# One-core frequency filter and 17x17 depthwise convolution: the filter slices' loads asked for earlier and in larger pieces, the residual's load later

**Trace summary.** One profiled execution on the slowest core, in us unless ns is written; L12 is line 12 of the kernel. 1 busy time (PEld: TensorE's weight loads), 2 busy tenths in 40 slices (PEclk: granted clock), 3 DMA queues, 4 the chain that ended last, 5 costly groups with the idle time before them and its releaser, 6 DMA issues.

```text
span 118.8 us, 4916 instructions
## 1 busy us (share of the span) xinstructions
PE 99.8 (84%) x2278; PEld 77.0 (65%) x2278; DVE 52.9 (45%) x137; ACT 37.1 (31%) x101; POOL 12.0 (10%) x8
## 2 busy tenths in 40 slices
PE   7989998999999999999899789889897888644410
PEld 7724757444499889898899679878797423243310
DVE  0000568777791016243799700000001987446781
ACT  2201224575795011101000300300301187678700
POOL 8995000000000000000000000000000000302000
PEclk9999999999999999999999999999999999965555
DMA  3999999950029999600006644510000000000674
GB/s 87 297 385 414 419 456 414 380 213 3 0 52 394 427 422 428 275 12 0 6 11 196 156 142 116 137 69 6 0 6 6 0 0 0 0 0 6 241 284 181
DMA packets 6116, 19.72 MB, mean 166 GB/s; under 512 B 816, under 2 KB 1488, under 8 KB 5072
## 3 DMA queue, kind: packets, MB, share of 16 engines
q1 hardware_dynamic: 5760, 19.26, 43.5%
q10 hardware_dynamic: 336, 0.16, 0.5%
HBM read 17.31 MB, written 2.10 MB: 163 GB/s over the span
## 4 chain that ended last, share of the span: by engine, by line
PE 69%; DVE 11%; issue 8%; DMA 4%; ACT 2%; SPq 1%; POOL 1%; POOLq 1%; DVEq 1%; ACTq 0%
PE ps L823 25%; PE ps L787 7%; PE ps L753 6%; PE ps L649 6%; PE ps L768 5%; PE ps L832 4%; DMA x<-x_pix 4%; PE ps L717 4%; PE ps L737 3%; PE ps L673 3%; DVE nat L627 3%; PE ps L659 2%; DVE xadd L558 2%; PE ps L854 1%; DVE st L562 1%
## 5 line engine op out<-in xcount | busy, mean ns | idle before, releaser
L823 PE MATMUL ps<-x,toep 64*64 64x112 f32 (+4 forms) x720 | 18.2, 255 | 2.5 <-issue 2.1
L823 PEld LDWEIGHTS ps<-x,toep 64*64 64x64 f32 x720 | 17.2, 132 | 3.5 <-issue 2.9
L823 PE MATMUL ps<-x,arena 64*64 64x112 f32 (+4 forms) x432 | 11.1, 255 | 1.4 <-issue 1.4
L823 PEld LDWEIGHTS ps<-x,arena 64*64 64x64 f32 x432 | 10.4, 132 | 2.0 <-issue 2.0
L340 POOL TENSOR_TENSOR gn<-gn,half 128x5 f32<-128x5 f32 (+1 forms) x2 | 2.0, 1014 | 95.4 <-DVE gn L587 95.4
L659 PE MATMUL ps<-const-float32-0.0 64*64 64x128 f32 x272 | 10.8, 316 | 0.8 <-PEq L932 0.8
L387 ACT COPY x<-ps 128x512 f32<-128x512 f32 x6 | 3.2, 589 | 25.8 <-PE ps L823 25.8
L659 PEld LDWEIGHTS ps<-const-float32-0.0 64*64 64x64 f32 x272 | 9.4, 160 | 2.3 <-issue 2.3
L551 DVE COPY x<-ps 128x384 f32<-128x384 f32 x1 | 0.6, 558 | 22.8 <-PE ps L823 22.8
L334 POOL MEMSET arena<- 128x11520 f32 x1 | 9.7, 9698 | 0.0
L832 PE MATMUL ps<-xadd,tail 128*128 128x512 f32 x16 | 7.9, 618 | 1.5 <-DVE xadd L558 1.2
(11 more groups left out here) (121 smaller groups left out, 124.5 us busy)
## 6 DMA issues: line engine op xcount, KB each, us to landing
toep<-w_toep SPq DMA_DIRECT2D x5, 1152.0 KB, 11.0
arena<-w_toep SPq DMA_DIRECT2D x8, 288.0 KB, 2.9
x<-x_pix SPq DMA_DIRECT2D x8, 256.0 KB, 5.2
xadd<-x_rows SPq DMA_DIRECT2D x1, 2048.0 KB, 15.0
out<-nat SPq DMA_DIRECT2D x8, 256.0 KB, 2.0
arena<-w_toep SPq DMA_DIRECT2D x1, 1152.0 KB, 13.5
nat<-x_turned SPq DMA_DIRECT2D x2, 512.0 KB, 7.5
toep<-c_ops SPq DMA_DIRECT2D x1, 1024.0 KB, 10.5
```

The lines of the kernel that those rows point to most:

```text
L823: last = mm(o.rearrange("p (b g) -> p b g", b=B)[:, :, g0:g1], taps(2 * t + j)[rows, 64 * (DELTA - d):64 * (DELTA - d) + 64], x1v[rows, 2 ...
```

**Starting point.**

| | before |
|---|---|
| device time, median of 3 runs | 120.74 us |
| lowest and highest | 118.36 and 121.36 us |
| the profiled execution's own time | 120.71 us |
| its span | 118.8 us |
| TensorE matmuls busy | 99.8 us (84%) |
| VectorE, ScalarE, GpSimd busy | 52.9, 37.1, 12.0 us |
| read from and written to HBM | 17.31 and 2.10 MB |

**Reference program.**

```python
# layer 0: a filter in the frequency domain, its kernel made from the data
xf = fftshift(fft2(x, norm='ortho'))
center = abs(xf).mean(channels)[middle 7x7]          # 49 numbers per image
kern = aniso_kernels(relu(center @ w1 + b1) @ w2 + b2)   # one 7x7 kernel per image
filt = conv7x7(xf.real, kern), conv7x7(xf.imag, kern)    # zero padded
x = ifft2(ifftshift(wr @ filt), norm='ortho').real + x   # wr mixes the channels; + x is the residual

# layer 1: a depthwise convolution and a gated block
y = depthwise_conv17x17(x, dw_w)
y = gelu(group_norm(pw_w @ y) * gamma + beta)
g = sigmoid(silu(mean(y) @ fc1_w.T + fc1_b) @ fc2_w.T + fc2_b)
return x + y * g
```

**Modification.** The three constants of the build go where the residual goes later, into `xadd`. So the rooms of the groups 0 to 3 are free from the start, and five groups are asked for at once, right behind the small constants of the tail. The residual is asked for when the build's last matmul is done (`built`). Group 5 waits for L737 as before. Groups 6 and 7 were asked for in eight pieces of 288 KB, one behind each of the convolution's first eight steps; now each is asked for whole, when the last filtered image is complete in PSUM (`u_psum` at four). No arithmetic changes.

```diff
--- before.py
+++ after.py
@@ -144,6 +144,7 @@
         x1 = sb("x1", [P, CH, B * GR])
         x1v = x1[:, :, :].rearrange("p c (b g) -> p c b g", b=B)
         xadd = sb("xadd", [P, 2, B, CH * (GR // 2)])
+        room = xadd[:, :, :, :].rearrange("p k b n -> p (k b n)")
         x1t = sb("x1t", [P, B, GR, N])
         arena = sb("arena", [P, 11776])
         toep1 = sb("toep1", [P, CH // 2 * TW])
@@ -152,9 +153,9 @@
         HOP1 = HOP0 + 2 * B * HOP_COLS[1]
         hop = [arena[:, 8192:HOP0].rearrange("p (b m n) -> p b m n", b=B, m=2),
                arena[:, HOP0:HOP1].rearrange("p (b m n) -> p b m n", b=B, m=2)]
-        opc_rows = toep1[:, 0:2048].rearrange("p (x n) -> p x n", x=XH)
-        proj = toep1[:, 2048:3072].rearrange("p (g q n) -> p g q n", g=GF, q=2)
-        mixc_rows = toep1[:, 3072:3072 + GRP // 2 * JY * COEF].rearrange("p (g n) -> p g n", g=GRP // 2)
+        opc_rows = room[:, 0:2048].rearrange("p (x n) -> p x n", x=XH)
+        proj = room[:, 2048:3072].rearrange("p (g q n) -> p g q n", g=GF, q=2)
+        mixc_rows = room[:, 3072:3072 + GRP // 2 * JY * COEF].rearrange("p (g n) -> p g n", g=GRP // 2)
         mixc = mixc_rows[0:TAPS2]
         taps1 = toep1[:, :].rearrange("p (c n) -> p c n", c=CH // 2)
         toep2 = sb("toep2", [P, TGROUP, TW])
@@ -309,20 +310,18 @@
             sp.dma_start(flat(proj), consts["project"]).then_inc(in_proj, 16)
             sp.dma_start(flat(mixc_rows), consts["mix"]).then_inc(in_mix, 16)
             sp.dma_start(flat(opc_rows), consts["ops"]).then_inc(in_ops, 16)
-            sp.dma_start(xadd[:, :, :, :], x_rows).then_inc(in_add, 16)
             for t, src in TAIL:
                 sp.dma_start(flat(t), src).then_inc(in_tail, 16)
             dram = weights["toep"]
-            sp.dma_start(tap_rooms[4], dram[4]).then_inc(t_in[4], 16)
+            for g in range(5):
+                sp.dma_start(tap_rooms[g], dram[g]).then_inc(t_in[g], 16)
             sp.wait_ge(built, len(BUILD))
-            for g in range(4):
-                sp.dma_start(tap_rooms[g], dram[g]).then_inc(t_in[g], 16)
+            sp.dma_start(xadd[:, :, :, :], x_rows).then_inc(in_add, 16)
             sp.wait_ge(h_psum, 2)
             sp.dma_start(tap_rooms[5], dram[5]).then_inc(t_in[5], 16)
-            for c in range(2 * TGROUP):
-                g, k = 6 + c // TGROUP, c % TGROUP
-                sp.wait_ge(ch_done, c + 1)
-                sp.dma_start(tap_rooms[g][:, k, :], dram[g][:, k, :]).then_inc(t_in[g], 16)
+            sp.wait_ge(u_psum, B4)
+            for g in (6, 7):
+                sp.dma_start(tap_rooms[g], dram[g]).then_inc(t_in[g], 16)
             for b in range(B):
                 sp.wait_ge(out_ready, b + 1)
                 sp.dma_start(out[b], y[:, b, :]).then_inc(out_done, 16)
@@ -810,7 +809,7 @@
                     pe.wait_ge(x1_ready, B4 + 1)
                 if 2 * t % TGROUP == 0:
                     group = 2 * t // TGROUP
-                    pe.wait_ge(t_in[group], 16 if group < 6 else 16 * TGROUP)
+                    pe.wait_ge(t_in[group], 16)
                 if t == STEPS_T - 1:
                     pe.wait_ge(dw_act, 2)
                 for d in SHIFTS:
```

**Predicted.** The prediction took TensorE to bound the kernel from the build to the convolution's end. To 120.7 us from before it added nothing and took nothing off, so 120.7 us was likeliest, range 118.6 to 121.8 us.

**Outcome.** Slower: a run takes 1.6% more time than it did.

The changed kernel took 121.42 us (median of 4 runs, 120.59 to 121.57), the kernel before 119.81 us (4 runs, 118.36 to 121.36; the fourth run joined the three of above): ratio 1.0156, 95% interval 1.0082 to 1.023. A longer comparison later gave 120.21 us (12 runs, 118.51 to 121.82) against 120.08 us (29 runs): ratio 1.0013, interval 0.996 to 1.0065. Ratios leave out every run that is more than 1.5% above the fastest of its own kernel; the medians beside them take all runs.

The account below looks back on a forecast made before the run.

Parts of the forecast that it names:

- 120.7 us, nothing added and nothing taken off: Whole kernel: the change leaves the earlier 120.7 us as the likeliest time; chance 0.81 of staying within 2%.
- The premise: Build to convolution's end: TensorE bounds the kernel and waits for no slices; its only load wait is 0.2 us, on input.
- at 8 and 9: TensorE's digits in the profile from the build to the end of the convolution, read as TensorE bounding the kernel there.
- the first wave: Loads at the start: 2.6 MB more, 6.3 us at 415 GB/s, ending near 33.1 us, before the next issue at 33.97.
- the residual lands near 41.4 us: Residual load of 2.1 MB: 34.0 + 7.4 = 41.4 us; VectorE's copy wants it at 41.45, harmless until 43.9 us.
- The strongest way to slower: Residual queues behind a late first wave, lands near 49.0 us and holds TensorE 5.1 us, for 125.8 us.
- groups 6 and 7 land near 64 us: Loads crossing the convolution's start: asked for near 55 us, 2.4 MB, landing near 64 us.
- from 79 us on: In the convolution: when TensorE was said to read groups 6 and 7, forecast to land near 64 us.
- The step that failed is the zero: Convolution's start: the burst of loads for groups 6 and 7 costs 0, within 0.5 us either way.
- The ground for the zero: Convolution's seven "issue" gaps, 3.6 us, come with 120 GB/s as without; L737 ran 128 matmuls in 4.17 us under 400 GB/s.

**Why the prediction missed the first comparison, and which of its steps was wrong.**

The outcome first. **The change makes no difference that can be measured: 12 runs of the changed kernel have a median of 120.21 us, 29 of the kernel before 120.08 us, ratio 1.0013 (0.996 to 1.0065).** The main cause is that the loads it moves were not waited for before and are not after: TensorE waits for no slice in either trace, and the only new wait, 4.4 us of VectorE for the residual, ends 0.8 us before TensorE needs VectorE's copy. A second effect exists, of the burst of groups 6 and 7 at the convolution's start, and was offset; by what is open (below).

The loss of 1.6% in the first comparison (121.42 against 119.81 us) did not repeat and came from four runs on each side. Two of the four of the kernel before took 118.36 and 118.88 us; of 52 later ones just one lay below 119.1 us. The changed kernel's four lay between 120.59 and 121.57 us, its next twelve between 118.51 and 121.82 us. The interval of 1.0082 to 1.023 was too narrow for that spread. What made those particular runs long or short stays open: the profiled pair of that comparison, 120.59 and 120.71 us, has no loss to be explained.

Point by point:

- "120.7 us, nothing added and nothing taken off": by the first comparison this missed, since its interval excluded no change, though the median of 121.42 us lay inside the range of 118.6 to 121.8 us and the loss within the 2% that had most of the chance. The forecast took its spread from three runs. In the long comparison the kernels lie 0.1% apart, at 120.2 and 120.1 us. That the total fits there is partly luck: one of its terms was wrong, and something not foreseen made up for it.
- The premise, that nothing waits for the slices and the change removes nothing from the path, held in every trace. (Of the digits "at 8 and 9" two in the convolution are 7, in the slices that hold its two longest gaps.)
- That the first wave, groups 0 to 4 asked for at once, ends near 33.1 us held: its last issue at 12.0 us and its longest landing of 21.1 us make 33.1 us.
- That the residual lands near 41.4 us, and could land as late as 43.9 us for nothing, held in its conclusion: it landed at 42.5 us, 1.1 us later than forecast, and TensorE was not held. The strongest way to slower, a landing at 49 us, did not come about, since the wave was through when the residual was asked for.
- That groups 6 and 7 land near 64 us held (63.5 us at the latest). That TensorE reads them "from 79 us on" is misread: what it first reads from `arena` at 79.5 us is group 5, and group 6 comes some 144 matmuls later, near 83 us. The slack was larger than thought, and nothing hangs on it.
- The step that failed is the zero, "within 0.5 us either way", for the burst, that is for groups 6 and 7 asked for whole as the convolution starts. The kernel before with this one part of the change took 120.90 us, ratio 1.0115 (1.0033 to 1.0198), some 1.4 us by the ratio (0.4 to 2.4) and 0.8 us by the medians. The chain shows where. In the convolution TensorE stands still at times, always a multiple of 128 matmuls apart, for which the profile names no releaser. In all three traces with the burst this happens after the first 40 matmuls and again 128 later, for 0.04 + 0.75, 0.31 + 0.47 and 1.35 + 0.20 us; in the four with the eight pieces or with no loads 295 to 422 matmuls run without a gap. So the burst costs 0.8 to 1.6 us in these first two gaps.
- The ground for the zero was that the convolution's gaps come with 120 GB/s of loads as without, and that L737, the matmuls ahead of the filter, ran its 128 in 4.17 us under 400 GB/s. The first half is a fair reading of the traces: with the pieces under way the gaps average 0.61 us (four places in each of three traces, from the 296th matmul on), and further on in the same traces, without loads, 0.54 us (three places in each). But it says nothing of a burst of 335 to 412 GB/s. The second half proves nothing: all transfers from 34 to 38 us moved 262 GB/s, not 400, and 128 matmuls in 4.17 us are slower than the 3.4 to 4.0 us in which blocks of 128 followed each other in the convolution, so a late block could hardly have shown. That loads matter there at all is shown by two kernels that left groups 6 and 7 out: with no loads beside the convolution 119.60 us against 120.83 us of the kernel before (ratio 0.988, 0.982 to 0.994), with loads of 242 GB/s throughout 125.17 us (1.037, 1.029 to 1.045).
- What such a gap is, is read from its place and from the transfers: 128 matmuls with their weight loads are 256 instructions, instructions arrive in packets of 16 KB, 64 bytes times 256, and where no data are loaded the trace has one transfer of that size for each block. So TensorE most likely waits for its next instructions. No run changed this refill itself.
- Why the burst's cost isn't seen in the whole is open, with two readings. One is that the eight pieces, which it replaces, cost as much: the ratios of 0.988 without either and of 1.001 for the exchange speak for it, but the gaps don't show it, since 0.61 and 0.54 us are too close; 0.37 us in the same four places behind a burst and 0.35 us with no loads look smaller, but the gaps without any load vary from 0.15 to 0.80 us. The other is that the wave of five groups brings something: the changed kernel with the pieces put back had a ratio of 0.993 (0.986 to 0.9996) to the kernel before, and the changed kernel's 1.0013 lies 1.0% below the 1.0115 of the burst without the wave. But the 0.993 counts only 3 of 12 runs, and the medians of all, 120.23 and 120.08 us, show no gain. Both may hold.

The Trainium skill, "DMA: Bandwidth & Descriptors", section Queues, rings and completion order, says that each DMA engine takes turns between its queues, a packet at a time. By that rule a load delays a fetch of instructions without stopping it, and the sums agree, though no run shows the turns themselves: at 242 GB/s of loads the gaps summed to 6.9 us, without them to 3.1 us.

**What to carry to other kernels.**

A load moved within its slack changes nothing: look for the wait that it ends before moving it. Where the chain shows "issue" gaps at a fixed count of instructions, the engine is likely short of instructions, and heavy loads that run beside it can have a price though nobody waits for their data: try them ahead of that stretch, and don't put a burst at its start. Where single runs lie 2.5% apart, four against four don't settle 1.6%; an unedited copy of the kernel before, timed beside, tells what a ratio is worth.

**What was not expected of the hardware.**

- In the convolution 128 matmuls take 3.25 us (25.4 ns each), but once the first gap had come, a block of 128 came only every 3.4 to 4.0 us in the traces of before and after, at a full granted clock, and so too at the convolution's end, where all transfers together moved 5 GB/s.
- The gaps come in sizes: of the 61 in the eight traces 52 lie near 0.2 us (0.15 to 0.25), 0.45 us (0.40 to 0.52) or 0.75 us (0.70 to 0.80). What makes the steps is open.
- Loads of 242 GB/s into rooms that nobody reads raised the gaps from 3.1 to 6.9 us, and one gap of 2.12 us was followed by a granted clock of 0.59 over four us, where 256 matmuls took up to 1.5 us more. The matmuls of the other blocks took no longer than without these loads, 3.2 to 3.3 us for 128.
- The gaps of the unedited changed kernel summed to 3.8 us in one execution and 2.1 us in another (120.59 and 118.51 us), which is most of the difference of the two times.
